# One score unit in every slot, and the first output row finished and measured ahead of the attention work

## The chip, the cores and the metric

The kernel runs on one core of one Trainium2 chip. The metric is device time in microseconds (us) of one execution, lower is better. The engines meant below are PE (matrix products), DVE and ACT (elementwise work), POOL (elementwise work too) and SP (issues the transfers).

## What is computed

Eight batches of 128 rows with 512 features go through a cross-attention layer and a feed-forward layer with low-rank experts, both with a residual. Cut to what matters:

```
q = layernorm(x) @ Wq + bq                    # 32 heads of 128, in 8 groups of 4
k, v = split(ctx @ Wkv + bkv)                 # 8 heads of 128, one for each group
x = x + (softmax(q @ k.T * 128**-0.5) @ v) @ Wo + bo
n = layernorm(x)
y = n @ W_base.T + b_base
alpha = softmax(log(prior[active] + 1e-12) + (n @ router_W.T + router_b)[active])
x = x + y + sum_e alpha[e] * 2.0 * (n @ lora_A[active[e]].T @ lora_B[active[e]].T)
```

## The kernel before

All is float32. Where a product needs more than one fast pass, each operand is split into a high part, rounded to the reduced form (fp32r), and a low part that holds the rest, and three matmuls are added: high by high, low by high, high by low. The scores are the exception: their operands stay f32, and `scores` issues four f32 matmuls, which the profile counts as eight records.

After a first stage, which makes keys and values, the work is a row of **slots** u = -8 .. 65. A **unit** v = 0 .. 63 is one group of four heads for one batch: v = 8g + b. `LAST` = 56 is the first unit of the last group. Every engine has its own program, written as a loop over the slots, and the engines meet only in semaphores; within an engine the order is that of the code. In slot u

- PE scores units ahead (`scored_in`), multiplies one or two pieces ("products", six matmuls each) of the queries of the next group, applies the probabilities of unit u+1 to the values (`attend`, three matmuls into `att_ps`), and multiplies unit u by its part of Wo (`project`, twelve matmuls into `out_ps`). Where a slot has one product or none, `projects_first` puts `project(u)` ahead of `attend(u+1)`. In each group of eight slots the first six have two products, the last two have one; in the last group, slots 53 to 56 have one.
- DVE makes the low half of the turned probabilities of unit u+1 (`pt_low`), the negated row maxima of unit u+3 (`maxes`), then stores product results, normalises unit u+3 (`normalise`: reciprocal, multiply), turns it in blocks (`turn_blocks`), adds unit u to its rows (`add_y`), and makes the low half of attention's result u+1 (`ot_low`).
- ACT copies the high halves (`store_pt`, `store_ot`), takes the exponentials of unit u+3 (`exps`), and stores and splits other tiles. POOL makes low halves of weights, and of the probabilities from unit 58 on.
- SP sends the turned blocks of unit u+3 to memory and reads them back in the turned layout (`swap_blocks`). The blocks written in slot u are read by ACT in slot u+2.

Before the change `scored_in` gives an odd slot u the units u+3 and u+4, and an even slot none.

From slot 56 on each batch of rows is finished: `add_y` adds the last group's part, `row_stats` and `row_aggr` measure mean and variance, `power` (POOL) makes the inverse root, `second_norm` (DVE) writes the normalised rows, and slot 57 + b on PE turns them (`turn_x2(b)`), multiplies by the low-rank and router weights (`lora_in(b)`), and slot 58 + b does the base product (`base_high`, `base_low`) and the rest (`turn_za`, `lora_out`). ACT's `turn_x2` copies the turned rows out of PSUM, for `lora_in`. `lora_weights` and `lora_select` in slots 55 and 57 are small matmuls that prepare weights.

## Time and profile before

| | before |
|---|---|
| median of 3 runs | 580.66 us (580.46 to 580.92) |
| time of the profiled execution | 580.63 us |
| its span, first to last instruction | 578.5 us |
| granted TensorE clock, mean | 0.999 of full speed |
| PE busy | 567.7 us of 578.5 |
| DVE, ACT, POOL busy | 373.0, 328.4, 285.2 us |

The time is that of the whole execution, the span lies within it. Matmuls overlap, so a row of the timeline may last 0.39 us while the next one starts 0.23 us later; PE's pace is read from the starts, and a wait of PE from the distance between two starts.

### The profile page before, as it was taken

The page shows a single profiled execution, that of the slowest core. Times are in us where ns is not written, and L with a number is a line of the kernel's source. Part 1 is how long each engine was busy: PE and PEld are TensorE (multiplying, and loading weights), DVE is VectorE, ACT ScalarE, POOL GpSimd, SP SyncE. Part 2 cuts the span into 40 slices and gives each one's busy share as a digit, 9 for nine tenths or more (in the row PEclk, how much of TensorE's full clock was granted, in tenths as well). Part 3 has the DMA queues.
Part 4 walks back from the last instruction along what each step waited for, and adds up shares of the span by engine and source line. Part 5 has one row for each costly group of instructions (what it writes and reads, how often), then busy time and mean ns, then how long its engine had stood idle before and what let it go on. Part 6 is the DMA issues. An engine that isn't in the chain of part 4 may idle for free.

```text
span 578.5 us, 8936 instructions
## 1 busy us (share of the span) xinstructions
PE 567.7 (98%) x2782; PEld 472.9 (82%) x2782; DVE 373.0 (64%) x655; ACT 328.4 (57%) x981; POOL 285.2 (49%) x296
## 2 busy tenths in 40 slices
PE   8999999999999999999999999999999999989997
PEld 7888888878887888888888888888888888868885
DVE  3973221366786777667776876686677667877654
ACT  6245476466647655566656466656655566644421
POOL 2467697554766474446424552645274313533331
PEclk9999999999999999999999999999999999999999
DMA  8977745446544553454445445544643546232301
GB/s 288 349 222 208 261 133 213 107 149 183 151 112 127 179 143 92 144 148 147 127 130 167 117 115 150 157 113 118 188 141 83 147 112 200 74 74 56 110 36 56
DMA packets 78258, 84.28 MB, mean 146 GB/s; under 512 B 8434, under 2 KB 51442, under 8 KB 77956
## 3 DMA queue, kind: packets, MB, share of 16 engines
q1 hardware_dynamic: 78212, 83.72, 49.1%
q8 instruction: 23, 0.38, 0.3%
q14 instruction: 23, 0.19, 0.1%
HBM read 54.33 MB, written 29.36 MB: 145 GB/s over the span
## 4 chain that ended last, share of the span: by engine, by line
PE 69%; DVE 5%; ACT 2%; POOL 1%; issue 1%; ACTq 0%; DVEq 0%
PE out_ps L1302 27%; PE score_ps L1276 8%; PE qx_ps L1212 4%; PE qx_ps L1213 4%; PE qx_ps L1214 4%; PE qy_ps L1214 3%; PE qy_ps L1212 3%; PE qy_ps L1213 3%; PE att_ps L1212 2%; PE att_ps L1214 2%; PE att_ps L1213 2%; PE qy_ps L1375 2%; ACT prob L806 1%; PE qy_ps L1382 1%; POOL wo_lo L564 1%
## 5 line engine op out<-in xcount | busy, mean ns | idle before, releaser
L806 ACT ACTIVATE prob<-score_ps,neg_max 128x128 f32<-128x128 f32 x256 | 90.7, 366 | 139.6 <-DVE neg_max L1046 139.6
L564 POOL TENSOR_TENSOR wq_lo<-sum_q,wq_hi 128x256 fp32r<-128x256 f32 x64 | 51.1, 806 | 113.4 <-ACT wq_hi L709 113.4
L1302 PE MATMUL out_ps<-wo_hi,ot_hi 128*128 128x512 f32 x224 | 87.9, 392 | 0.2 <-DVE ot_lo L1072 0.2
L1302 PE MATMUL out_ps<-wo_hi,ot_lo 128*128 128x512 f32 x224 | 87.6, 391 | 0.0
L1302 PE MATMUL out_ps<-wo_lo,ot_hi 128*128 128x512 f32 x224 | 87.2, 389 | 0.0
L564 POOL TENSOR_TENSOR wq_lo<-raw_q,wq_hi 128x256 fp32r<-128x256 f32 x48 | 42.0, 886 | 34.9 <-ACT wq_hi L709 34.9
L982 DVE TENSOR_TENSOR pt_lo<-pt_raw,pt_hi 128x512 fp32r<-128x512 f32 x58 | 54.2, 934 | 6.5 <-ACT pt_hi L709 6.1
L1072 DVE SCALAR_TENSOR_TENSOR ot_lo<-att_ps,bias_v,ot_hi 128x512 fp32r<-128x512 f32 x64 | 46.9, 734 | 11.7 <-ACT ot_hi L819 10.4
L819 ACT ACTIVATE ot_hi<-att_ps,bias_v 128x512 fp32r<-128x512 f32 x64 | 44.9, 702 | 16.1 <-PE att_ps L1214 16.0
L1081 DVE TENSOR_TENSOR y<-out_ps,y 128x512 f32<-128x512 f32 x64 | 43.3, 676 | 16.4 <-PE out_ps L1302 16.4
L806 ACT ACTIVATION_READ_ACCUMULATOR prob<-score_ps,neg_max 128x1 f32 x256 | 51.9, 203 | 0.0
L1212 PE MATMUL qx_ps<-xn_hi,wq_hi 128*128 128x512 f32 x128 | 51.3, 401 | 0.0
L1213 PE MATMUL qx_ps<-xn_lo,wq_hi 128*128 128x512 f32 x128 | 50.2, 392 | 0.0
L1302 PEld LDWEIGHTS out_ps<-wo_hi,ot_hi 128*128 128x128 f32 x224 | 42.1, 188 | 9.9 <-DVE ot_lo L1072 0.6
L1214 PE MATMUL qx_ps<-xn_hi,wq_lo 128*128 128x512 f32 x128 | 50.1, 392 | 0.0
L564 POOL TENSOR_TENSOR wo_lo<-raw_o,wo_hi 128x512 fp32r<-128x512 f32 x28 | 38.2, 1385 | 23.3 <-ACT wo_hi L709 23.3
L1302 PEld LDWEIGHTS out_ps<-wo_hi,ot_lo 128*128 128x128 f32 x224 | 42.0, 188 | 9.4
L1302 PEld LDWEIGHTS out_ps<-wo_lo,ot_hi 128*128 128x128 f32 x224 | 42.1, 188 | 9.2
L1059 DVE TENSOR_TENSOR prob<-prob,inv_sum 128x512 f32<-128x512 f32 x64 | 45.9, 718 | 2.2
L1067 DVE STREAM_TRANSPOSE turned<-prob 128x512 f32<-128x512 f32 x64 | 45.5, 712 | 2.2
L1057 DVE RECIPROCAL inv_sum<-exp_sum 128x4 f32<-128x4 f32 x64 | 11.2, 175 | 54.6 <-ACT prob L806 54.6
L709 ACT ACTIVATE pt_hi<-pt_raw 128x512 fp32r<-128x512 f32 x64 | 40.8, 638 | 5.1 <-DMA pt_raw<-pt_kept 3.9
(202 smaller groups left out, 1349.8 us busy)
## 6 DMA issues: line engine op xcount, KB each, us to landing
pt_kept<-turned SPq DMA_DIRECT2D x256, 64.0 KB, 1.8
pt_raw<-pt_kept SPq DMA_DIRECT2D x64, 256.0 KB, 2.7
raw_q<-in_wq SPq DMA_DIRECT2D x32, 256.0 KB, 3.4
raw_o<-in_wo SPq DMA_DIRECT2D x32, 256.0 KB, 3.3
v_kept<-vst SPq DMA_DIRECT2D x16, 256.0 KB, 4.5
k_kept<-kst SPq DMA_DIRECT2D x12, 256.0 KB, 3.5
ctx_raw<-in_ctx_t SPq DMA_DIRECT2D x8, 256.0 KB, 5.5
raw_v<-in_wv SPq DMA_DIRECT2D x8, 256.0 KB, 5.4
```

Of the source, the lines that this page charges most:

```text
L564: return nc.gpsimd.tensor_tensor(dst, a, b, ALU.subtract)
L806: last = nc.scalar.activation(prob[:, h, :], score_ps[:, par, h * P:(h + 1) * P], ACT.Exp, bias=neg_max[:, par, h:h + 1], accum_out=exp_su ...
L819: nc.scalar.activation(ot_hi[:, t % 2, :], att_ps[:, :], ACT.Identity, bias=bias_v[:, t // B:t // B + 1]).then_inc(othi_stored, 1)
L982: return nc.vector.tensor_tensor(dst, a, b, ALU.subtract)
L1059: nc.vector.tensor_tensor(prob[:, :, :], prob[:, :, :], inv_sum[:, par, :].unsqueeze(2).to_broadcast([P, H, P]), ALU.mult).then_inc(normed, 1)
L1067: nc.vector.transpose(turned_32[:, :, :, :].rearrange("p c h i -> p h c i"), prob[:, :, :].rearrange("p h (c j) -> p h c j", c=H)).then_in ...
L1072: nc.vector.scalar_tensor_tensor(ot_lo[:, t % 2, :], att_ps[:, :], bias_v[:, t // B:t // B + 1], ot_hi[:, t % 2, :].bitcast(F32), ALU.add, ...
L1212: nc.tensor.matmul(dst, s_hi, m_hi, start=start and i == 0, stop=False, skip_group_check=onto)
L1213: nc.tensor.matmul(dst, s_hi, m_lo, start=False, stop=False, skip_group_check=onto)
L1214: ins = nc.tensor.matmul(dst, s_lo, m_hi, start=False, stop=stop and i == n - 1, skip_group_check=onto)
L1276: ins = nc.tensor.matmul(score_ps[:, v % 2, h * P:(h + 1) * P], q, k_t[g % 2][:, b * P:(b + 1) * P], start=True, stop=True)
L1302: ins = nc.tensor.matmul(out_ps[:, :], s[:, par, cols], m, start=(h == 0 and i == 0), stop=(h == H - 1 and i == 2))
```

## The change

It has these parts.

1. `scored_in`: every slot u scores unit u+3 alone.
2. Slot 57 projects first as well (`projects_first`), and there PE turns the first normalised rows (`turn_x2(0)`) between `project(57)` and `attend(58)`. ACT copies these rows ahead of `store_ot(58)`.
3. In slot 56 DVE adds unit 56 to its rows and measures them (`first_stats`) and makes `ot_lo` of unit 57, all ahead of normalising unit 59; POOL's `power(0)` goes ahead of its `pt_low(58)`.
4. In slot -1 DVE makes `pt_low(1)` after it has normalised and turned unit 2, where it did so before.

No operation is added or left out.

```diff
--- before.py
+++ after.py
@@ -312,7 +312,7 @@
 
         def scored_in(u):
 
-            return [v for v in (u + 3, u + 4) if unit(v)] if u % 2 else []
+            return [u + 3] if unit(u + 3) else []
 
         def pt_early(t):
 
@@ -347,7 +347,7 @@
 
         def projects_first(u):
 
-            return u <= LAST and len(slot_products(u)) < 2
+            return u <= LAST + 1 and len(slot_products(u)) < 2
 
         def by_head(raw):
 
@@ -695,9 +695,11 @@
                     add_bo(BO_SLOTS.index(u))
                 if turn is not None:
                     x2_low(turn)
+                if u == LAST:
+                    power(0, 1, 5)
                 if unit(u + 2) and u >= LAST:
                     pt_low(u + 2)
-                if LAST <= u < UNITS:
+                if LAST < u < UNITS:
                     power(u - LAST, 1, 4 + u - LAST + 1)
                 for c in BASE_PARTS.get(u, ()):
                     base_low_part(c)
@@ -915,6 +917,10 @@
                     store_k(JOBS[n][1])
                 if u in VALUE_SLOTS:
                     values_high(VALUE_SLOTS[u])
+                if u == LAST + 1:
+                    act.wait_ge(az_done, 2)
+                    copy(az[:, :, :], qx_ps[:, 1, 0:C * (JR + E_ACT)].rearrange("p (c n) -> p c n", c=C)).then_inc(az_stored, 1)
+                    turn_x2(turn)
                 if unit(u + 1) and u != -1:
                     store_ot(u + 1)
                 for g_, i in slot_products(u):
@@ -922,10 +928,7 @@
                         high_q(NQ * g_ + i + RING)
                 for c in BASE_PARTS.get(u, ()):
                     base_high_part(c)
-                if u == LAST + 1:
-                    act.wait_ge(az_done, 2)
-                    copy(az[:, :, :], qx_ps[:, 1, 0:C * (JR + E_ACT)].rearrange("p (c n) -> p c n", c=C)).then_inc(az_stored, 1)
-                if turn is not None and u < UNITS:
+                if turn is not None and LAST + 1 < u < UNITS:
                     turn_x2(turn)
                 if u == LAST - 3:
                     act.wait_ge(base_in, 16)
@@ -1157,9 +1160,14 @@
                 dve.wait_ge(bsel_hi, 3)
                 minus(b_stack[rows, :], qy_ps[rows, 1, :], b_stack[rows, :].bitcast(F32)).then_inc(bsel_stored, 1)
 
+            def first_stats(u):
+
+                dve.wait_ge(y_added, u + 1)
+                row_stats(0, 0)
+                row_aggr(0, 1, B)
+
             for u in ALL_SLOTS:
                 turn, mix = ffn_batches(u)
-                late = u % B == 0
                 if unit(u + 1) and pt_early(u + 1):
                     pt_low(u + 1)
                 if unit(u + 3):
@@ -1167,16 +1175,20 @@
                 for g, i in slot_products(u):
                     if ORDER[g][i][1] not in SUM_X:
                         store_qy(g, i)
-                if u == -1:
-                    pt_low(1)
+                if u == LAST:
+                    add_y(u)
+                    first_stats(u)
+                    ot_low(u + 1)
                 if unit(u + 3):
                     normalise(u + 3)
                     turn_blocks(u + 3)
-                if unit(u) and projects_first(u):
+                if u == -1:
+                    pt_low(1)
+                if unit(u) and projects_first(u) and u != LAST:
                     add_y(u)
                 if mix is not None:
                     za_low(mix)
-                if unit(u + 1):
+                if unit(u + 1) and u != LAST:
                     ot_low(u + 1)
                 if u == LAST - 3:
                     bias_rows()
@@ -1184,12 +1196,12 @@
                     b_low()
                 if unit(u) and not projects_first(u):
                     add_y(u)
-                if LAST <= u < UNITS:
+                if LAST < u < UNITS:
                     dve.wait_ge(y_added, u + 1)
                     row_stats(u - LAST, u - LAST)
                 if turn is not None:
                     gate_logits(turn)
-                if LAST <= u < UNITS:
+                if LAST < u < UNITS:
                     row_aggr(u - LAST, 1, B + u - LAST)
                 if mix is not None:
                     dve.wait_ge(ffn_done, mix + 1)
@@ -1410,9 +1422,11 @@
                     job(n)
                 if unit(u) and projects_first(u):
                     project(u)
+                if u == LAST + 1:
+                    turn_x2(turn)
                 if unit(u + 1):
                     attend(u + 1)
-                if turn is not None and u < UNITS:
+                if turn is not None and LAST + 1 < u < UNITS:
                     turn_x2(turn)
                 if mix is not None and u < UNITS:
                     turn_za(mix)
```

PE at the border of slots 9 and 10 (units 12 and 13). `score_ps` rows are scores, `out_ps` rows are `project`, `qx_ps` rows a product. Before, the end of slot 9's predecessor, then both units:

```order
L1302 MATMUL out_ps<-wo_lo,ot_hi 128x512
L1302 MATMUL out_ps<-wo_hi,ot_lo 128x512
L1276 MATMUL score_ps<-k_odd,q_two_odd 128x128 [waits exped,qy_stored]
L1276 MATMUL score_ps<-k_odd,q_two_odd 128x128 x3
L1276 MATMUL score_ps<-k_odd,q_two_odd 128x128 [waits exped]
L1276 MATMUL score_ps<-k_odd,q_two_odd 128x128 x3
L1212 MATMUL qx_ps<-xn_hi,wq_hi 128x512 [waits qx_stored,wq_lo_done]
L1213 MATMUL qx_ps<-xn_lo,wq_hi 128x512
```

and the start of slot 10, with no scores:

```order
L1302 MATMUL out_ps<-wo_lo,ot_hi 128x512
L1302 MATMUL out_ps<-wo_hi,ot_lo 128x512
L1212 MATMUL qx_ps<-xn_hi,wq_hi 128x512 [waits qx_stored,wq_lo_done]
L1213 MATMUL qx_ps<-xn_lo,wq_hi 128x512
L1214 MATMUL qx_ps<-xn_hi,wq_lo 128x512
```

After, slot 9 has unit 12 alone:

```order
L1314 MATMUL out_ps<-wo_hi,ot_lo 128x512
L1288 MATMUL score_ps<-k_odd,q_two_odd 128x128 [waits exped,qy_stored]
L1288 MATMUL score_ps<-k_odd,q_two_odd 128x128 x3
L1224 MATMUL qx_ps<-xn_hi,wq_hi 128x512 [waits qx_stored,wq_lo_done]
L1225 MATMUL qx_ps<-xn_lo,wq_hi 128x512
```

and unit 13 stands at the start of slot 10:

```order
L1314 MATMUL out_ps<-wo_hi,ot_lo 128x512
L1288 MATMUL score_ps<-k_odd,q_two_odd 128x128 [waits exped]
L1288 MATMUL score_ps<-k_odd,q_two_odd 128x128 x3
L1224 MATMUL qx_ps<-xn_hi,wq_hi 128x512 [waits qx_stored,wq_lo_done]
L1225 MATMUL qx_ps<-xn_lo,wq_hi 128x512
L1226 MATMUL qx_ps<-xn_hi,wq_lo 128x512
```

Four f32 matmuls moved from one border between `out_ps` and `qx_ps` to the next one.

DVE in slot -1, where `pt_lo` is that of unit 1 and `inv_sum`, `prob`, `turned` are those of unit 2. Before:

```order
L1095 SCALAR_TENSOR_TENSOR q_two_even<-qy_ps,q_two_even 128x512 [waits qx_stored,q_done] x2
L982 TENSOR_TENSOR pt_lo<-pt_raw,pt_hi 128x512 [waits pthi_stored]
L1057 RECIPROCAL inv_sum<-exp_sum 128x4 [waits exped]
L1059 TENSOR_TENSOR prob<-prob,inv_sum 128x512 [waits inverted]
L1067 STREAM_TRANSPOSE turned<-prob 128x4x4x32 [waits pt_out,normed]
L1072 SCALAR_TENSOR_TENSOR ot_lo<-att_ps,bias_v,ot_hi 128x512 [waits othi_stored]
```

After:

```order
L1098 SCALAR_TENSOR_TENSOR q_two_even<-qy_ps,q_two_even 128x512 [waits qx_stored,q_done] x2
L1060 RECIPROCAL inv_sum<-exp_sum 128x4 [waits exped]
L1062 TENSOR_TENSOR prob<-prob,inv_sum 128x512 [waits inverted]
L1070 STREAM_TRANSPOSE turned<-prob 128x4x4x32 [waits pt_out,normed]
L985 TENSOR_TENSOR pt_lo<-pt_raw,pt_hi 128x512 [waits pthi_stored]
L1075 SCALAR_TENSOR_TENSOR ot_lo<-att_ps,bias_v,ot_hi 128x512 [waits othi_stored]
```

The `pt_lo` row moved from ahead of the reciprocal to behind the block transpose; `ot_lo` of unit 0 follows in both.

DVE in slot 56. `y` and `stats` are the rows of the first batch, `q_one<-y` is `second_norm(0)`, `ot_lo` is unit 57's, and the three rows from `inv_sum` on are unit 59's. Before:

```order
L1095 SCALAR_TENSOR_TENSOR q_two_odd<-qy_ps,q_two_odd 128x512 [waits qx_stored,q_done]
L1057 RECIPROCAL inv_sum<-exp_sum 128x4 [waits exped]
L1059 TENSOR_TENSOR prob<-prob,inv_sum 128x512 [waits inverted]
L1067 STREAM_TRANSPOSE turned<-prob 128x4x4x32 [waits pt_out,normed]
L1081 TENSOR_TENSOR y<-out_ps,y 128x512 [waits projected]
L1072 SCALAR_TENSOR_TENSOR ot_lo<-att_ps,bias_v,ot_hi 128x512 [waits othi_stored]
L994 BN_STATS stats<-y 128x6 [waits y_added]
L999 BN_AGGR mean_rstd<-stats 128x2 [waits stats_done]
L1002 TENSOR_SCALAR mean_rstd<-mean_rstd 128x1 [waits aggr_done]
L1006 TENSOR_SCALAR q_one<-y,mean_rstd 128x512 [waits rstd_done]
L1046 TENSOR_REDUCE neg_max<-score_ps 128x4 [waits scored]
```

After:

```order
L1098 SCALAR_TENSOR_TENSOR q_two_odd<-qy_ps,q_two_odd 128x512 [waits qx_stored,q_done]
L1084 TENSOR_TENSOR y<-out_ps,y 128x512 [waits projected]
L997 BN_STATS stats<-y 128x6 [waits y_added]
L1002 BN_AGGR mean_rstd<-stats 128x2 [waits stats_done]
L1005 TENSOR_SCALAR mean_rstd<-mean_rstd 128x1 [waits aggr_done]
L1075 SCALAR_TENSOR_TENSOR ot_lo<-att_ps,bias_v,ot_hi 128x512 [waits othi_stored]
L1060 RECIPROCAL inv_sum<-exp_sum 128x4 [waits exped]
L1062 TENSOR_TENSOR prob<-prob,inv_sum 128x512 [waits inverted]
L1070 STREAM_TRANSPOSE turned<-prob 128x4x4x32 [waits pt_out,normed]
L1009 TENSOR_SCALAR q_one<-y,mean_rstd 128x512 [waits rstd_done]
L1049 TENSOR_REDUCE neg_max<-score_ps 128x4 [waits scored]
```

The three rows of unit 59 moved behind the sum, the statistics and `ot_lo`; the norm still stands last, ahead of unit 60's maxima.

PE in slot 57, from `lora_select` on. `qx_ps<-ident` rows are `turn_x2(0)`, `az` rows `lora_in(0)`. Before:

```order
L1344 MATMUL qy_ps<-raw_q,sel_r 96x512 [waits qy_stored]
L1212 MATMUL att_ps<-pt_hi,v_hi_odd 128x512 [waits otlo_stored,ptlo_stored]
L1213 MATMUL att_ps<-pt_lo,v_hi_odd 128x512
L1214 MATMUL att_ps<-pt_hi,v_lo_odd 128x512
L1242 MATMUL qx_ps<-ident,q_one 128x128 [waits qx_stored,rows_normed]
L1242 MATMUL qx_ps<-ident,q_one 128x128 x3
L1302 MATMUL out_ps<-xn_hi,ot_hi 128x512 [waits y_added,otlo_stored]
```

After, from the last matmul of `project(57)` on:

```order
L1314 MATMUL out_ps<-xn_hi,ot_lo 128x512
L1254 MATMUL qx_ps<-ident,q_one 128x128 [waits qx_stored,rows_normed]
L1254 MATMUL qx_ps<-ident,q_one 128x128 x3
L1224 MATMUL att_ps<-pt_hi,v_hi_odd 128x512 [waits otlo_stored,ptlo_stored]
L1225 MATMUL att_ps<-pt_lo,v_hi_odd 128x512
L1226 MATMUL att_ps<-pt_hi,v_lo_odd 128x512
L1368 MATMUL qx_ps<-az,q_first 128x36 [waits az_stored,x2t_stored]
L1368 MATMUL qx_ps<-az,q_first 128x36 x3
L1288 MATMUL score_ps<-k_odd,q_two_odd 128x128 [waits exped]
L1288 MATMUL score_ps<-k_odd,q_two_odd 128x128 x3
L1387 MATMUL qy_ps<-xn_hi 128x512 [waits x2hi_stored,wb_lo_done]
```

`project(57)` moved ahead of both, `attend(58)` behind `turn_x2(0)`, and unit 61's scores now stand between `lora_in(0)` and the base product.

## Rows read from the trace of the kernel before

**Rows 1.** The page: span, and busy time of PE

```profile
span 578.5 us, 8936 instructions
PE 567.7 (98%) x2782; PEld 472.9 (82%) x2782; DVE 373.0 (64%) x655; ACT 328.4 (57%) x981; POOL 285.2 (49%) x296
```

**Rows 2.** Timeline of PE, slot 27: start us, length us, instruction, count

```profile
303.08 1.95 PE L1276 MATMUL score_ps<-k_odd,q_two_odd 128*128 128x128 f32 x16
304.79 0.48 PE L1212 MATMUL qx_ps<-xn_hi,wq_hi 128*128 128x512 f32 x1
305.10 0.39 PE L1213 MATMUL qx_ps<-xn_lo,wq_hi 128*128 128x512 f32 x1
305.33 0.40 PE L1214 MATMUL qx_ps<-xn_hi,wq_lo 128*128 128x512 f32 x1
```

**Rows 3.** Timeline, start of the even slot 38: PE's first matmul, DVE's maxima

```profile
379.20 0.39 PE L1212 MATMUL qy_ps<-xn_hi,wq_hi 128*128 128x512 f32 x1
...
380.63 0.68 DVE L1046 TENSOR_REDUCE neg_max<-score_ps 128x4 f32<-128x512 f32 x1
```

**Rows 4.** Timeline, slot 32: DVE's low half, and `attend(33)` on PE

```profile
338.38 0.94 DVE L982 TENSOR_TENSOR pt_lo<-pt_raw,pt_hi 128x512 fp32r<-128x512 f32 x1
...
339.38 0.50 PE L1212 MATMUL att_ps<-pt_hi,v_hi_even 128*128 128x512 f32 x1
```

**Rows 5.** Timeline, slots -1 and 0: DVE, and `attend(1)` on PE

```profile
117.96 0.69 DVE L1095 SCALAR_TENSOR_TENSOR q_two_even<-qy_ps,q_two_even 128x512 f32<-128x512 f32 x1 [0.68 <-PE qy_ps L1214]
...
119.37 0.69 DVE L982 TENSOR_TENSOR pt_lo<-pt_raw,pt_hi 128x512 fp32r<-128x512 f32 x1 [0.72 <-ACT pt_hi L709]
...
121.55 0.71 DVE L1072 SCALAR_TENSOR_TENSOR ot_lo<-att_ps,bias_v,ot_hi 128x512 fp32r<-128x512 f32 x1
```

```profile
120.96 0.39 PE L1214 MATMUL qy_ps<-xn_hi,wq_lo 128*128 128x512 f32 x1
122.40 0.47 PE L1212 MATMUL att_ps<-pt_hi,v_hi_even 128*128 128x512 f32 x1 [1.06 <-DVE ot_lo L1072]
```

**Rows 6.** Timeline, slot 8: `attend(9)`, POOL's weights, last head of `project(8)`

```profile
177.00 0.50 PE L1212 MATMUL att_ps<-pt_hi,v_hi_odd 128*128 128x512 f32 x1 [0.39 <-DVE pt_lo L982]
...
177.50 2.55 POOL L564 TENSOR_TENSOR wo_lo<-raw_o,wo_hi 128x512 fp32r<-128x512 f32 x2
...
180.11 0.50 PE L1302 MATMUL out_ps<-wo_hi,ot_hi 128*128 128x512 f32 x1
```

**Rows 7.** Timeline, slot 54: last matmul of the product, first of `project(54)`

```profile
486.94 0.39 PE L1214 MATMUL qy_ps<-xn_hi,wq_lo 128*128 128x512 f32 x1
...
487.51 0.50 PE L1302 MATMUL out_ps<-wo_hi,ot_hi 128*128 128x512 f32 x1 [0.18 <-DVE ot_lo L1072]
```

**Rows 8.** Timeline, slots 56 to 58: first matmuls of the parts, and DVE

```profile
500.98 0.50 PE L1302 MATMUL out_ps<-xn_hi,ot_hi 128*128 128x512 f32 x1 [0.46 <-DVE ot_lo L1072]
...
505.32 0.18 DVE L1057 RECIPROCAL inv_sum<-exp_sum 128x4 f32<-128x4 f32 x1 [0.97 <-ACT prob L806]
...
509.88 0.55 DVE L1006 TENSOR_SCALAR q_one<-y,mean_rstd 128x512 f32<-128x512 f32 x1 [0.68 <-POOL mean_rstd L588]
...
510.48 0.65 PE L1242 MATMUL qx_ps<-ident,q_one 128*128 128x128 f32 x4 [1.10 <-DVE q_one L1006]
...
513.87 1.08 PE L1356 MATMUL qx_ps<-az,q_first 128*128 128x36 f32 x8
...
518.99 0.66 PE L1242 MATMUL qx_ps<-ident,q_one 128*128 128x128 f32 x4 [0.52 <-DVE q_one L1006]
```

**Rows 9.** Timeline: blocks turned on DVE, read back by ACT, units 35 and 58

```profile
343.67 0.71 DVE L1067 STREAM_TRANSPOSE turned<-prob 128x512 f32<-128x512 f32 x1
...
350.19 0.63 ACT L709 ACTIVATE pt_hi<-pt_raw 128x512 fp32r<-128x512 f32 x1
...
498.99 0.71 DVE L1067 STREAM_TRANSPOSE turned<-prob 128x512 f32<-128x512 f32 x1
...
506.39 0.63 ACT L709 ACTIVATE pt_hi<-pt_raw 128x512 fp32r<-128x512 f32 x1 [0.53 <-DMA pt_raw<-pt_kept]
```

## Prediction, made before the changed kernel ran

> **What bounds the kernel now.** I read the page first, then the list of PE's waits, then the timeline of PE from start to start, since matmul rows overlap. PE is busy 567.7 of 578.5 us [rows 1], and between slots 9 and 52 its starts follow each other at 0.23 us with no gap in any slot but those named below. So DVE's, ACT's and POOL's idle time is worth nothing there: what counts is what PE issues, and the few places where it waits. There are four: the start of the attention work [rows 5], slot 8 [rows 6], slots 54 and 56 [rows 7, 8], and the first normalised rows in slots 57 and 58 [rows 8]. The reader should see in rows 5 that the distance between two starts (1.44 us, where 0.23 is the pace) says more than the idle time in brackets (1.06), because a matmul's end is modelled.
>
> **The change, part by part.** The sum is made against the profiled execution's 580.63 us, which is 2.1 us more than its span and stands 0.03 under the median of the runs, 580.66; I take them as equal. What a measurement of this kernel can tell from no change is about 0.2%, 1.16 us.
>
> *Splitting the scores.* Sixteen f32 records take 304.79 - 303.08 = 1.71 us, 0.107 each, so one unit takes 0.855 and both kernels pay that 64 times. But the first fp32r matmul behind them keeps the next one waiting 0.31 us, against 0.23 for the one after [rows 2]: 0.08 to 0.09 for each change from f32 to fp32r, at every border of this sort, with none the other way. Before there are 32 groups of scores, after there are 64: 32 new borders, at the even slots -2 to 60. Two cost nothing: in slot 58 `lora_in(0)` (f32) stands ahead of the scores, so the change was paid already, and in slot 56 PE waits anyway for `ot_lo(56)` [rows 8], which unit 58's chain sets, not the scores. 30 x 0.085 = **+2.6 us** (2.4 to 2.7 at the ends of the reading).
>
> The Trainium skill, "TensorE: Matmul & The Clock Gate", section "Back-to-back issue gap", gives the distance of two matmuls from the columns alone, N/2.4 + 2.5 ns, some 216 ns for 512. This trace disagrees behind f32 work, where it shows 310 ns [rows 2]; by that form this term would be nought.
>
> *Can DVE keep up with scores that come later in even slots?* In slot 38 DVE starts the maxima 1.43 us after PE's first matmul of the slot [rows 3], and in the other even slots later still (2.6 in slot 32, by the order behind `pt_lo` there [rows 4]). One unit's scores end about 0.9 + 0.2 us after the slot's start. So the maxima do not wait for them: DVE comes to them late because of its own queue, as in odd slots. Behind the maxima are ACT's exponentials, the normalising, the turning, SP's transfers, and in DVE's queue `ot_lo` and `add_y`; none moves against its slot. Two-product slots become 7.1 us each where they were 6.2 and 8.0. The read-back needs 5.8 us from the end of the block transpose to `pt_hi` at the best (344.38 to 350.19), 6.7 in the last group (499.70 to 506.39) [rows 9]; it has nearly two slots. I take no new wait, bounded below by this nothing and above by the rival on DVE.
>
> *Slots 0, 16, 24, 32, 40, 48, and `attend`.* In slot 32 `attend(33)` starts at 339.38, just as `pt_lo` ends at 339.32, and its first matmul lasts 0.50 instead of 0.39 [rows 4]: a touch of waiting costs 0.1. The same stands in slots 16, 24, 40 and 48, and in slot 2. With scores ahead, PE comes 0.94 us later to these, DVE at most a few tenths. Six times 0.1 = **-0.6** (0 to -0.6).
>
> *The start.* `attend(1)` waits for `ot_lo(0)`: 1.44 - 0.23 = 1.21 us, and 0.08 more on its first matmul [rows 5]. DVE's queue there: product stored by 118.65, `pt_lo(1)` waits 0.72 for ACT until 119.37, and unit 2's three steps follow, though their exponentials are long done; `ot_lo(0)` starts at 121.55. Moved, the three steps (120.06 to 121.55, 1.5 us) fill that hole. Slot -1 also has one unit of scores less, so that its products, `attend(0)` and `pt_hi(1)` come some 0.77 earlier: three steps from 117.95 to 119.45, `pt_lo(1)` to 120.15, `ot_lo(0)` to 120.9. PE, with two borders more, comes to `attend(1)` at 120.96 + 0.23 + 0.17 = 121.36. The wait is gone: **-1.3** (-0.6 if only the reordering counts).
>
> *Slot 8.* `attend(9)` is 0.55 late for `pt_lo` and `project(8)`'s last head 0.21 late for POOL's `wo_lo`, which ends at 180.05, each with 0.11 of refill [rows 6]: 0.97 in all. PE now gets there 0.09 later counted from slot 7, while POOL's work hangs on ACT's copy in slot 7 and comes only about 0.3 earlier. So most of it comes back as POOL's: I take **-0.4** (-0.1 to -0.97).
>
> *Slot 54.* `project(54)` starts 0.57 behind the matmul before it, 0.34 over the pace, and pays 0.11 of refill [rows 7]. With 0.94 us of scores ahead it is covered: **-0.45** (or 0 if DVE falls back as much).
>
> *Slots 56 to 58.* Counted from `project(56)` at 500.98 [rows 8]. PE without waits: projection 2.9, `attend(57)` 0.7, one unit of scores 0.86, the small weights 2.05, so `project(57)` starts at 507.5, ends at 510.4; the turned rows take 0.4, `attend(58)` 0.8, to 511.6. DVE: before, nine instructions from the reciprocal at 505.32 to the norm's end at 510.43 last 4.5 us without their waits. After, they start with the sum behind `project(56)`, at 504.1, and end near 508.9. The power is ready by then, as it is started before POOL's low half. So `turn_x2(0)` no longer waits (1.10 idle before, 1.26 by the starts), and unit 60's maxima start 1.4 earlier. ACT then needs maxima 0.7, exponentials 1.4, az 0.2, the copy 0.6: `lora_in(0)` at 511.8 instead of 513.87. But unit 61's 0.86 now stands behind it: base product 513.6 to 516.4, `attend(59)` to 517.1. `turn_x2(1)` needs POOL: unit 59 turned at 508.35, 6.1 us of transfer (between the two of rows 9), ACT 0.65, POOL's low half 1.3, power 0.6, norm 0.55: 517.6, against 518.99. What is late next is `lora_in(1)`, whose chain begins with unit 61's maxima behind that norm, and moves with it. **-1.3** (-0.8 with 6.7 us of transfer, -0.5 if also ACT's queue slips; at most -2.6, when the three waits of this stretch vanish).
>
> Moving POOL's low half behind the power costs it 0.6 us, hidden by `project(57)`, now ahead of `attend(58)`; uncovered it would cost that 0.6. ACT's earlier copy delays `ot_hi(58)`, which `project(58)` needs only in slot 58.
>
> Sum: 2.6 - 0.6 - 1.3 - 0.4 - 0.45 - 1.3 = **-1.4 us**: 580.63 - 1.4 = **579.2 us**. With all ends bad for the change (+2.7 - 0.6 - 0.1 - 0.5) it is 582.1, with all good (+2.4 - 0.6 - 1.3 - 0.97 - 0.45 - 2.6) 577.1.
>
> **The rivals.**
> 1. *The savings are half given back.* The freed places are chains, and each has a second link: POOL in slot 8, ACT's copies in 57, the transfer in 58. With nothing in slots 8 and 54 and 0.5 in 56 to 58: 2.6 - 0.6 - 1.3 - 0.5 = +0.2, so 580.8. For it: every wait here had a follower within 1 us. Against: the start is the largest, and its chain leaves 0.5 us.
> 2. *Slower: DVE's queue in slots 8g and 8g+1.* There `pt_lo` ends 2.7 us after the slot's start [rows 4] and will be needed at 0.94 + 2.76 = 3.7. DVE's and ACT's serial loop (low half, maxima, exponentials, two stores, normalising, turning, `ot_lo`, sum) is about 7.0 us long, the slot 7.1, where before a short slot was followed by one of 8.0 in which DVE caught up. If `pt_lo` falls behind by 1.0 us, `attend` waits, and does so in each group: 0.3 and 0.1 of refill, seven times, 2.8 us, to 582.0. For it: `pt_lo` lasts 0.69 in one place and 0.94 in another [rows 4, 5]. The Trainium skill, "GPSIMD Engine Reference", "Specifications", says that POOL shares SBUF interfaces with DVE and contends with DVE instructions of two SBUF inputs, which `pt_lo` is; the trace agrees in that it is long where POOL runs. Against: a 1.0 us margin.
> 3. *A new border costs nothing*: PE's next matmul would follow at 0.23 us, whatever came before. Then only the savings count, 580.63 - 4.0 = 576.6. Against it stands every border of the trace [rows 2]. The rule of the Trainium skill's page on TensorE, above, would have it so.
>
> **How the numbers follow.** My forecast 0.54, alone 578.5 to 580.2; rival 1 0.28 (580.2 to 581.6); rival 2 0.14 (581.6 to 583.5); rival 3 0.04. Cut off 0.04 below and about half of rival 2 above, and a little more on both sides: the range is 578.3 to 582.0. Faster by over 0.2% is below 579.5: two thirds to three quarters of my own case, 0.40, all of rival 3, and a little of rival 1: 0.46. Slower, above 581.8: 0.13. The rest, 0.41, is no change.
>
> **What would show it.** Right: `attend(1)` 0.23 us behind the matmul before it; 0.31 us behind each of the 64 groups of scores; no idle bracket of PE in slots 54, and in 57 ahead of the turned rows; `turn_x2(1)` about 1.3 us earlier against `project(56)`. Wrong: PE idle with `<-DVE pt_lo` or `ot_lo` in slots 8g, 8g+1 or 8g+7 (rival 2), or `wo_lo` and `ot_lo` still named in slots 8 and 54 (rival 1). The prediction fails if a wait repeats in each group, since seven of 0.2 us outweigh it.

## The result, and the profile after

The changed kernel takes 576.34 us (576.07, 576.60, 575.36 and 576.63 in four runs) where the kernel before, beside it, took 580.62: a ratio of 0.9921 (95% interval 0.9905 to 0.9937), 0.8% faster. Measured again among the experiments it was 575.67 against 581.04, 0.9909 (0.9892 to 0.9925). The prediction was 579.2, with a range that began at 578.3: the direction was right, the gain came out three times as large as forecast (4.3 us for 1.4), and the time lies near rival 3's 576.6.

The profiled execution of the changed kernel took 576.60 us. From its page, as in [rows 1]:

```profile
span 574.5 us, 8936 instructions
PE 566.9 (99%) x2782; PEld 474.9 (83%) x2782; DVE 369.2 (64%) x655; ACT 328.9 (57%) x981; POOL 288.6 (50%) x296
```

**The border.** Timeline of PE at the start of slot 28, which now has unit 31's scores, to be laid beside the sixteen records of [rows 2]:

```profile
301.84 1.05 PE L1288 MATMUL score_ps<-k_odd,q_two_odd 128*128 128x128 f32 x8
302.64 0.48 PE L1224 MATMUL qx_ps<-xn_hi,wq_hi 128*128 128x512 f32 x1
302.96 0.39 PE L1225 MATMUL qx_ps<-xn_lo,wq_hi 128*128 128x512 f32 x1
303.19 0.40 PE L1226 MATMUL qx_ps<-xn_hi,wq_lo 128*128 128x512 f32 x1
```

Read it by starts. Eight f32 records take 302.64 - 301.84 = 0.80 us, and the second fp32r matmul comes 0.32 after the first. One unit from its first record to the second fp32r matmul: 1.12 us. Two units in [rows 2]: 1.71 + 0.31 = 2.02. Two groups of one are 2 x 1.12 = 2.24, less the 0.23 that the second fp32r matmul takes anyway in the slot that had no scores: 2.01. Splitting cost nothing, although 0.09 over the pace stands behind every one of the groups, as forecast. The reason is in the 0.80: half of 1.71 is 0.855. The last f32 record is followed by the fp32r matmul 0.03 us later, where records within the group stand 0.11 apart (both read from single records, the same behind all groups from slot 9 to 52). What the border takes behind the switch it has given back ahead of it.

**The start.** Timeline of slots -1 and 0, against [rows 5]: DVE's three steps of unit 2, `pt_lo(1)`, `ot_lo(0)`, and PE's last product matmul and `attend(1)`:

```profile
119.43 0.18 DVE L1060 RECIPROCAL inv_sum<-exp_sum 128x4 f32<-128x4 f32 x1 [0.20 <-ACT prob L808]
119.64 0.69 DVE L1062 TENSOR_TENSOR prob<-prob,inv_sum 128x512 f32<-128x512 f32 x1
120.36 0.71 DVE L1070 STREAM_TRANSPOSE turned<-prob 128x512 f32<-128x512 f32 x1
...
121.00 0.65 DVE L985 TENSOR_TENSOR pt_lo<-pt_raw,pt_hi 128x512 fp32r<-128x512 f32 x1
...
121.57 0.74 DVE L1075 SCALAR_TENSOR_TENSOR ot_lo<-att_ps,bias_v,ot_hi 128x512 fp32r<-128x512 f32 x1
...
122.42 0.39 PE L1226 MATMUL qy_ps<-xn_hi,wq_lo 128*128 128x512 f32 x1
122.65 0.39 PE L1224 MATMUL att_ps<-pt_hi,v_hi_even 128*128 128x512 f32 x1
```

`attend(1)` follows at the pace, 0.23, where it took 1.44. The hole of 0.72 ahead of `pt_lo` is gone.

**Slots 8 and 54.** Timeline of slot 8, then of slot 54, against [rows 6] and [rows 7]:

```profile
176.32 2.55 POOL L564 TENSOR_TENSOR wo_lo<-raw_o,wo_hi 128x512 fp32r<-128x512 f32 x2
...
176.51 0.39 PE L1224 MATMUL att_ps<-pt_hi,v_hi_odd 128*128 128x512 f32 x1
...
179.26 0.39 PE L1314 MATMUL out_ps<-wo_hi,ot_hi 128*128 128x512 f32 x1
```

```profile
485.36 0.40 PE L1226 MATMUL qy_ps<-xn_hi,wq_lo 128*128 128x512 f32 x1
485.60 0.39 PE L1314 MATMUL out_ps<-wo_hi,ot_hi 128*128 128x512 f32 x1
```

No bracket stands on PE's rows. POOL's two `wo_lo` end at 178.87, 0.39 ahead of the last head that needs them, where they had ended at 180.05 with PE waiting. PE, counted without its waits, comes at the same time as before: 180.11 less the 0.86 that it had waited in this slot by then is 179.25, and it is 179.26 now. POOL comes 1.18 earlier. Where POOL's 1.18 us come from stands in slot 7, where DVE makes the low half of unit 8 while POOL adds a bias to rows. Before, then after:

```profile
169.07 1.29 POOL L583 TENSOR_TENSOR y<-y,bo_all 128x512 f32<-128x512 f32 x1
169.13 1.77 DVE L982 TENSOR_TENSOR pt_lo<-pt_raw,pt_hi 128x512 fp32r<-128x512 f32 x1
```

```profile
168.91 0.82 DVE L985 TENSOR_TENSOR pt_lo<-pt_raw,pt_hi 128x512 fp32r<-128x512 f32 x1
169.14 1.74 POOL L583 TENSOR_TENSOR y<-y,bo_all 128x512 f32<-128x512 f32 x1
```

DVE's row had started 0.06 us behind POOL's and lasted 1.77; now it starts 0.23 ahead and lasts 0.82. DVE's maxima behind it come 1.17 earlier (170.83, then 169.66), and with them ACT's exponentials, its copy of the weights, and POOL's `wo_lo`.

**Slots 56 to 58**, against [rows 8]:

```profile
498.68 0.50 PE L1314 MATMUL out_ps<-xn_hi,ot_hi 128*128 128x512 f32 x1 [0.22 <-DVE ot_lo L1075]
...
504.76 1.45 POOL L564 TENSOR_TENSOR pt_lo<-pt_raw,pt_hi 128x512 fp32r<-128x512 f32 x1 [0.53 <-ACT pt_hi L711]
...
505.74 0.76 DVE L1009 TENSOR_SCALAR q_one<-y,mean_rstd 128x512 f32<-128x512 f32 x1
...
508.08 0.60 PE L1254 MATMUL qx_ps<-ident,q_one 128*128 128x128 f32 x4
...
509.36 1.08 PE L1368 MATMUL qx_ps<-az,q_first 128*128 128x36 f32 x8
...
515.07 0.66 PE L1254 MATMUL qx_ps<-ident,q_one 128*128 128x128 f32 x4 [0.17 <-DVE q_one L1009]
```

`turn_x2(0)` waits for nothing; `turn_x2(1)` comes 515.07 - 498.68 = 16.39 us behind `project(56)`, where it came 18.01 behind.

**The first stage.** Here the changed kernel's profile is worse, in code that the change doesn't touch. PE's first job, from the 4th matmul on, in the profile before and then in the one after:

```profile
7.54 0.52 PE L1212 MATMUL score_ps<-wv_hi,ctx_hi 128*128 128x512 f32 x1
7.90 0.40 PE L1213 MATMUL score_ps<-wv_lo,ctx_hi 128*128 128x512 f32 x1
8.13 0.40 PE L1214 MATMUL score_ps<-wv_hi,ctx_lo 128*128 128x512 f32 x1
```

```profile
7.64 0.63 PE L1224 MATMUL score_ps<-wv_hi,ctx_hi 128*128 128x512 f32 x1
8.07 0.63 PE L1225 MATMUL score_ps<-wv_lo,ctx_hi 128*128 128x512 f32 x1
8.50 0.63 PE L1226 MATMUL score_ps<-wv_hi,ctx_lo 128*128 128x512 f32 x1
```

Matmuls follow each other at 0.43 us and not at 0.23, and do so until 11.06, where before it ended at 7.54. This is the spacing of TensorE's lower level, 1.2 GHz: in the drop shown in the last section the same spacing stands beside a granted clock of 0.57. (Here the profile gives 1.00 for both, but its record of the clock begins only at 11.13 us, and at 7.81 before; the time ahead of the record is counted as full.) All the work behind comes later by it: the first product of the queries starts 1.49 us later. Over the sixteen profiled executions that start lies between 84.09 and 85.75 us, and at 84.27 and 85.67 in two executions of one kernel, so this is chance, and it hides 1.5 us of the gain in this one profile. The experiments are therefore read from that product on.

### The profile page after: what moved, and what is told of

The parts are those of the page before. It is cut to its first block, busy times and chain, and to the rows that moved or that the text cites. A ratio compares the mean times of both kernels' runs of the same rounds, so it can differ in the third digit from the quotient of the medians.

```text
span 574.5 us, 8936 instructions
## 1 busy us (share of the span) xinstructions
PE 566.9 (99%) x2782; PEld 474.9 (83%) x2782; DVE 369.2 (64%) x655; ACT 328.9 (57%) x981; POOL 288.6 (50%) x296
## 4 chain that ended last, share of the span: by engine, by line
PE 93%; DVE 4%; ACT 1%; DMA 1%; issue 1%; POOL 0%; SPq 0%; DVEq 0%; ACTq 0%
PE out_ps L1314 29%; PE score_ps L1288 9%; PE qx_ps L1226 5%; PE qx_ps L1225 5%; PE qx_ps L1224 5%; PE att_ps L1224 4%; PE att_ps L1226 4%; PE att_ps L1225 4%; PE qy_ps L1226 4%; PE qy_ps L1225 4%; PE qy_ps L1224 4%; PE score_ps L1224 2%; PE score_ps L1225 2%; PE score_ps L1226 2%; PE qy_ps L1387 2%; PE out_ps L1226 1%
## 5 line engine op out<-in xcount | busy, mean ns | idle before, releaser
L564 POOL TENSOR_TENSOR wq_lo<-sum_q,wq_hi 128x256 fp32r<-128x256 f32 x64 | 53.3, 839 | 116.1 <-ACT wq_hi L711 116.0
L985 DVE TENSOR_TENSOR pt_lo<-pt_raw,pt_hi 128x512 fp32r<-128x512 f32 x58 | 50.4, 868 | 6.0 <-ACT pt_hi L711 5.6
L1224 PE MATMUL qx_ps<-xn_hi,wq_hi 128*128 128x512 f32 x128 | 53.0, 414 | 0.0
L1049 DVE TENSOR_REDUCE neg_max<-score_ps 128x4 f32<-128x512 f32 x64 | 43.5, 680 | 2.5 <-PE score_ps L1288 2.5
```

The costliest lines, as they stand in the source:

```text
L564: return nc.gpsimd.tensor_tensor(dst, a, b, ALU.subtract)
L985: return nc.vector.tensor_tensor(dst, a, b, ALU.subtract)
L1224: nc.tensor.matmul(dst, s_hi, m_hi, start=start and i == 0, stop=False, skip_group_check=onto)
```

## The experiments

**The table.** Each row is one profiled execution. The columns are microseconds between starts on PE: the first product of the queries, `attend(8)`, `attend(11)`, `attend(53)`, `project(56)`, and the end of DVE's last instruction; the output's transfer, 2.5 us in every execution, is left out. Where odd slots score two units, 0.81 us of scores stand in the first column that stand in the second elsewhere.

```
kernel                     to att(8) to att(11) to att(53) to proj(56) to end     sum
before                         88.93      18.64     284.11       25.22  75.06  491.95
changed                        86.60      18.49     283.51       24.50  73.37  486.47
changed, again                 86.62      18.49     283.49       24.49  73.75  486.85
scores only                    87.48      18.49     283.49       24.50  74.79  488.75
scores only, again             87.08      18.49     283.54       24.50  73.77  487.39
scores and pt_low(1)           86.64      18.49     283.49       25.18  74.43  488.24
all but the scores             88.08      18.63     284.03       25.21  74.64  490.59
39 borders more                86.67      18.52     283.91       24.50  74.31  487.90
without part 2                 86.61      18.49     283.49       24.50  73.47  486.56
without part 3                 86.63      18.49     283.49       24.49  74.69  487.80
scores ahead of lora_in        86.61      18.49     283.49       24.50  74.03  487.13
lora_weights(0) later          87.03      18.49     283.53       25.06  73.48  487.58
three orders more              86.64      18.49     283.49       24.12  72.81  485.55
the first of the three         86.63      18.49     283.49       24.12  74.01  486.74
the second                     86.95      18.49     283.49       24.49  73.37  486.80
the third                      86.63      18.49     283.49       24.50  73.06  486.17
```

The middle columns repeat to 0.05 us where the order is the same. The others do not: two executions of the scores-only kernel differ by 0.4 us in the first column and by 1.0 in the last. The kernel before has one profile, so a difference from it of a few tenths in these columns says little.

**The changed kernel again.**

> The changed kernel once more, for the size of the effect on another day and for its first stage. In the first profile of the changed kernel the first product of the queries stood 1.49 us later than before, though nothing ahead of it was changed. If that was chance (the clock granted at the start), the distance is another one here, and the time falls to about 575.2 us where it is nought. If it comes from the change, the first product is 1.5 us late again and the time is 576.3 us.

Measured: 575.67 us (five runs, 575.16 to 577.22), ratio 0.9909 (0.9892 to 0.9925). The first product starts 0.20 us later than in the profile before, not 1.49. The late start of the first profile was chance; from that product on the change is worth 491.95 - 486.85 = 5.1 us here and 5.5 in the first profile, both against the one profile of the kernel before.

**The scores alone.**

```diff
-            return [v for v in (u + 3, u + 4) if unit(v)] if u % 2 else []
+            return [u + 3] if unit(u + 3) else []
```

> The kernel before with the first part of the change alone: every slot scores unit u+3. Theory A (as predicted: each new border from f32 to fp32r costs 0.085 us on top of the scores' own time): +2.6 for 30 borders, -0.6 for attend in slots 2 to 48, -0.6 of the start, -0.4 in slot 8, -0.45 in slot 54: 581.2 us. Theory B (a border costs nothing in all, since the last f32 record is followed by the fp32r matmul after 0.03 us instead of 0.11): the same without the 2.6, and slot 8's wait gone whole (-0.97): about 578.0 us.

Measured: 577.57 us, ratio 0.9940 (0.9928 to 0.9953), a clear gain where theory A had a loss. Theory A is out: from the first product on 3.2 us are gained (4.6 in the second execution, below), and nothing is paid at the borders. In the table it equals the changed kernel from `attend(8)` to `project(56)`. The waits of slot 8 are gone whole. What this execution does pay are two waits outside those columns: `attend(4)` comes 0.3 us late for DVE's `pt_lo`, with 0.1 behind it, and `attend(58)` 1.35 late for POOL's.

**Everything but the scores.** `scored_in` of before in the changed kernel.

> The changed kernel with the old scored_in (odd slots two units, even slots none), so parts 2 to 4 alone. Both theories on the border agree here: the start -0.6 to -1.3, slots 56 to 58 -1.3 to -1.6, so 577.7 to 578.7 us. What it adds: if this and the run with the first part alone make up the whole gain of 4.3 us, the parts do not help each other; if slots 56 to 58 need the single unit of scores to gain, this one stays above 579.3 us.

Measured: 579.31 us, ratio 0.9963 (0.9950 to 0.9975). The waits of slots 8, 54 and 56 stay, and of the tail's 1.3 to 1.7 us only 0.4 is gained; with 0.85 at the start that makes 491.95 - 490.59 = 1.36 us for parts 2 to 4 by themselves. The median misses the expected 577.7 to 578.7, but four of the nine runs lie at 577.8 to 578.4 and five at 579.3 to 580.2, and the profile is of one of the five. In it POOL's low half of unit 58 starts 0.17 us ahead of DVE's multiply for unit 59, which then lasts 1.64 us where it takes 0.69; unit 59 is turned 1 us later, and `attend(59)` waits 1.10. So that slots 56 to 58 need the single scores to gain is not shown: the one profiled execution had this collision, and the faster four were not profiled. At the start either edit alone takes most of the wait: `attend(1)` comes 0.92 us earlier with the scores alone, 0.81 with the order alone, 1.24 with both.

**39 borders more.** The direct test of the disputed price. In the changed kernel each unit's scores are cut in two, and the projection's last head stands between:

```diff
+                    if h == H - 1 and halved(u + 1):
+                        scores(u + 4, (0, 1))
...
-                    scores(v)
+                    scores(v, (2, 3) if halved(u) else range(H))
```

> The changed kernel with 39 borders more: in 39 slots the scores' heads 0 and 1 are issued ahead of the last head (three fp32r matmuls) of the projection before, heads 2 and 3 where they were. Theory A: 39 x 0.085 = 3.3 us more than the changed kernel, 579.6 us. Theory B: no difference, 576.3 us within 0.4. In the trace each group of four f32 records is followed by a first fp32r matmul after which the next one comes at 0.32 us under both theories; they differ in the distance from the last fp32r matmul ahead of the group to the second one behind it.

Measured: 577.16 us, ratio 0.9933 (0.9921 to 0.9945). That is 1.5 us above the changed kernel's 575.67 beside it, where A wanted 3.3 and B nothing; the two intervals overlap, and the trace says more. Timeline of PE at the border of slots 9 and 10:

```profile
192.37 0.39 PE L1320 MATMUL out_ps<-wo_hi,ot_lo 128*128 128x512 f32 x1
192.59 0.61 PE L1288 MATMUL score_ps<-k_odd,q_two_odd 128*128 128x128 f32 x4
192.96 0.48 PE L1320 MATMUL out_ps<-wo_hi,ot_hi 128*128 128x512 f32 x1
193.27 0.40 PE L1320 MATMUL out_ps<-wo_lo,ot_hi 128*128 128x512 f32 x1
193.50 0.39 PE L1320 MATMUL out_ps<-wo_hi,ot_lo 128*128 128x512 f32 x1
193.74 0.60 PE L1288 MATMUL score_ps<-k_odd,q_two_odd 128*128 128x128 f32 x4
194.10 0.48 PE L1224 MATMUL qx_ps<-xn_hi,wq_hi 128*128 128x512 f32 x1
194.41 0.39 PE L1225 MATMUL qx_ps<-xn_lo,wq_hi 128*128 128x512 f32 x1
```

Four records take 0.37 and 0.36 us, not half of 0.80: the short last interval comes once in each group. Between `attend(11)` and `attend(53)`, where 31 such cuts lie, the kernel is 0.41 us longer, 0.013 us for each, where theory A wanted 0.085. The rest of its 1.1 to 1.4 us is in the tail, which differs by as much between two executions of one kernel. Here too POOL's low half of unit 58 started 0.17 us ahead of DVE's multiply for unit 59, which lasted 1.64 us.

**Which part serves the first normalised rows.** Two runs undo part 2 (PE's and ACT's order in slot 57) and part 3 (DVE's and POOL's order in slots 56 and 57) in the changed kernel.

```diff
# without part 2
-            return u <= LAST + 1 and len(slot_products(u)) < 2
+            return u <= LAST and len(slot_products(u)) < 2
...
-                if u == LAST + 1:
-                    turn_x2(turn)
                 if unit(u + 1):
                     attend(u + 1)
# without part 3
-                if u == LAST:
-                    power(0, 1, 5)
...
-                if u == LAST:
-                    add_y(u)
-                    first_stats(u)
-                    ot_low(u + 1)
...
```

> The changed kernel without part 2: in slot 57 attend(58) and turn_x2(0) stand ahead of project(57) again, as does ACT's old order. Measured from project(56) to the end, the changed kernel takes 73.4 to 73.7 us, the kernel before 75.05, the kernel with the scores alone 74.8. Theory X, PE's order makes the gain: attend(58) waits for POOL's low half of unit 58, as it did with the scores alone (1.35 us there), and about 0.6 longer since the power now stands ahead of it; 75.0 to 75.4 us, 577.4 us in all. Theory Y, as predicted, DVE's and POOL's earlier norm makes it: turn_x2(0) finds its rows ready and 1.0 us of the gain stays, 74.0 us, 576.2 in all.

> The changed kernel without part 3: DVE and POOL in slots 56 and 57 in the old order, PE's project(57) still first. Theory X, PE's order makes the gain: with the scores alone the turned rows start 8.9 us behind project(56), and PE comes to them 9.4 us behind it when project(57) is first, so nothing waits: 73.4 to 73.7 us from project(56) to the end, 575.7 us in all. Theory Y, the earlier norm makes it: turn_x2(0) waits about 1 us, 74.7 us, 576.9 in all.

Measured: without part 2 576.13 us, ratio 0.9920 (0.9903 to 0.9938), tail 73.47, as the whole change. Without part 3 576.58, 0.9919 (0.9905 to 0.9932), tail 74.69, 0.9 to 1.3 longer. The ratios can't tell them apart, the traces, one for each, do: theory X is out. Without part 2 PE does wait for POOL's low half of unit 58:

```profile
505.33 0.50 PE L1223 MATMUL att_ps<-pt_hi,v_hi_odd 128*128 128x512 f32 x1 [0.93 <-POOL pt_lo L564]
...
506.13 0.60 PE L1253 MATMUL qx_ps<-ident,q_one 128*128 128x128 f32 x4
```

but with the turned rows 8.5 us behind `project(56)` and not 9.4, and `project(57)` behind them as cover for `lora_in(0)`, nothing is lost. Without part 3, `lora_in(0)` waits:

```profile
509.46 1.08 PE L1362 MATMUL qx_ps<-az,q_first 128*128 128x36 f32 x8 [1.29 <-ACT q_first L709]
```

Two more runs have neither part.

> The kernel before with parts 1 and 4, the scores and the low half of unit 1, without parts 2 and 3. Up to project(56) it is the changed kernel: 413.1 us from the first product of the queries to project(56). From there to the end: the changed kernel takes 73.4 to 73.7 us, the scores-only kernel took 74.8, in an execution whose granted clock stood at 0.52 between 507 and 510 us behind a wait of 1.35. If that drop belongs to the wait (theory X), it comes again: 74.8 us. If it was chance (theory Y), the tail without it is about 1.3 us shorter, 73.5 us, and parts 2 and 3 are worth next to nothing once scores stand in every slot.

> The scores-only kernel once more, for a third execution of the same tail. The same two theories: 74.8 us from project(56) to the end with a granted clock of about 0.5 behind the wait for POOL's low half of unit 58, or 73.5 us with a clock of 1.0.

Measured: 577.15 us, ratio 0.9934 (0.9917 to 0.9950), with parts 1 and 4, and 577.64 in a single run with the scores alone. Tails of 74.4 and 73.8 us, both at a granted clock of 1.00. So the drop to 0.52 does not belong to the wait (theory X out), and theory Y had the tail 0.3 to 0.9 too short. In the slower of the two POOL's low half of unit 58 started 6.55 us behind `project(56)`, in the faster 5.23: it waits for ACT's copy of unit 58's blocks. By these tails parts 2 and 3 together are worth 0.0 to 1.1 us, from execution to execution, and part 2 without part 3 costs 0.3 to 0.9; by the ratios (0.9934 without them, 0.9921 and 0.9909 with them) they are worth 0.8 to 1.5 us, with intervals that overlap. The exact worth stays open. Up to `project(56)` the first of the two was 0.7 us slower than expected, in slots 54 to 56.

**Two attempts on the waits that are left.**

```diff
# scores ahead of lora_in, units 61 and 62
+                    if v not in EARLY:
+                        scores(v)
...
+                if u + 4 in EARLY:
+                    scores(u + 4)
                 if turn is not None:
                     lora_in(turn)
# lora_weights(0) later
-                if u == LAST - 1:
+                if u == LAST:
                     lora_weights(0)
```

> The changed kernel, and units 61 and 62 are scored at the end of slots 57 and 58, ahead of lora_in(0) and lora_in(1), instead of at the start of slots 58 and 59. PE waits 0.15 to 0.54 us ahead of lora_in(0) and 0.68 ahead of lora_in(1) in the changed kernel; 0.8 us of scores fill each. If the chain behind lora_in(0) has that slack, -0.7 to -1.2 us: 575.0 us. Rival: lora_in(0) comes 0.3 to 0.6 later, and the wait ahead of lora_in(1), whose releaser hangs on it, comes back: no difference, 575.9 us.

> The changed kernel, and lora_weights(0) stands in slot 56 instead of slot 55, 1.3 us of small f32 matmuls between the scores and the product, ahead of project(56). In the changed kernel project(56) waits 0.38 us for the low half of attention's result 56 and pays 0.1 behind it. If that chain starts in slot 55 and keeps its time, the 1.3 us cover it: -0.5 us, 575.5 us. Rival: slot 55 loses the same 1.3 us of cover, and its own project or the chain behind it waits instead: no difference or up to 0.5 slower.

Measured: 576.12 us, ratio 0.9913 (0.9898 to 0.9929), and 576.81, 0.9922 (0.9906 to 0.9938). Neither gains by more than the runs differ. In the first, `lora_in(0)` and `lora_in(1)` no longer wait, but `attend(59)` comes 1.23 us over the pace, for POOL's low half of unit 59. That is neither the rival's mechanism nor lost cover: as many scores stand ahead of `attend(59)` as before. POOL's row starts 15.06 us behind `project(56)` and not 13.91, because the collision of the two runs above happened here as well:

```profile
504.39 1.27 POOL L564 TENSOR_TENSOR pt_lo<-pt_raw,pt_hi 128x512 fp32r<-128x512 f32 x1
504.56 1.65 DVE L1062 TENSOR_TENSOR prob<-prob,inv_sum 128x512 f32<-128x512 f32 x1
```

What this edit is worth without it stays open. In the second, `project(55)` waits 0.84 us in place of `project(56)`'s 0.38, as its rival said: moving work of PE moved the hole.

**Three orders of DVE more.** Here the late instruction is brought forward, not PE's cover moved.

```diff
+                if u == LAST - 1:
+                    add_y(u)
+                    ot_low(u + 1)
+                if mix == 0:
+                    za_low(mix)
                 if unit(u + 3):
                     turn_blocks(u + 3)
...
-                if u == LAST + 1:
-                    b_low()
...
                     row_aggr(u - LAST, 1, B + u - LAST)
+                if u == LAST + 1:
+                    b_low()
```

> The changed kernel with three orders of DVE more: in slot 55 the block transpose of unit 58 stands behind add_y(55) and ot_low(56); in slot 57 b_low stands behind row_aggr(1); in slot 58 za_low(0) stands between normalise(61) and its block transpose. Each aims at one wait of PE left in the changed kernel: 0.38 and 0.11 us ahead of and behind the first matmul of project(56), 0.37 ahead of turn_x2(1), 0.68 ahead of lora_in(1). If each goes alone and nothing follows it: -1.5 us, 84 to 85 us less noise; from the first product of the queries to the end 485.1 us, where the changed kernel has 486.5 and 486.9. Rival: the waits hand on to the next link (POOL's low half of unit 58, which starts 1.3 us later, and attend(59)'s), and half of it comes back: 486.0 us.

(In its third sentence the words "84 to 85 us less noise" are a slip and mean nothing.)

Measured: 574.52 us (six runs, 573.97 to 576.09), ratio 0.9894 (0.9877 to 0.9912), the fastest kernel of the study, 1.1% under the kernel before; 485.55 us from the first product on, between the two theories. The parts alone, one run each:

> The first of the three alone. If project(56) waits for DVE's queue, it comes 0.4 to 0.5 us earlier, counted from attend(53), and its wait is gone. If unit 58 is then late, attend(58) waits for POOL's low half behind turn_x2(0), and the 0.5 comes back there.

> The second alone: b_low (0.68 us of DVE) behind the aggregation in slot 57. turn_x2(1) waits 0.37 us in the changed kernel for the norm of the second batch. If b_low is what holds it, the wait falls to at most 0.1; if POOL's low half of unit 59, which ends 0.5 us before the power starts, holds it, only 0.2 is gained.

> The third alone: za_low(0) 0.7 us sooner, ahead of the block transpose of unit 61. The wait ahead of lora_in(1), 0.68 us, falls to 0.1 or less and the end comes 0.6 us earlier. Rival: ACT's copy of the turned rows, which ends 0.8 us before PE's wait does in the changed kernel, is the next link, and 0.2 us stay.

The first (575.49 us) takes the wait of `project(56)` away, 0.38 and 0.10 us, and all of it comes back: `lora_in(0)` waits 0.93. The second (575.91 us) does next to nothing, 0.30 of wait where the two profiles of the changed kernel have 0.33 and 0.37: POOL holds it, as its rival said. The third (575.25 us) takes the 0.68 away; `lora_in(1)` starts 9.3 us behind `lora_in(0)` instead of 9.9, and 0.3 of the 0.6 comes back by `lora_in(3)`. The timeline of that place in the changed kernel's second profile, and in the third edit's:

```profile
517.97 0.29 DVE L985 TENSOR_TENSOR za_stack<-qx_ps,za_stack 32x128 fp32r<-32x128 f32 x1
...
518.36 1.05 PE L1368 MATMUL qx_ps<-az,q_first 128*128 128x36 f32 x8 [0.52 <-issue]
```

```profile
517.21 0.29 DVE L985 TENSOR_TENSOR za_stack<-qx_ps,za_stack 32x128 fp32r<-32x128 f32 x1
...
517.66 0.98 PE L1371 MATMUL qx_ps<-az,q_first 128*128 128x36 f32 x8
```

The bracket names "issue", but the last of what `lora_in(1)` needs is DVE's low half of `za`, which ended 0.1 us ahead of PE's start. With that row 0.8 us sooner, PE's row has no bracket.

## Why the prediction missed

The step that failed is the first of the sum, **splitting the scores**: "30 x 0.085 = +2.6 us". Measured: 0.0 for each pair of groups, 0.013 for a border in the run with 39 more. The 0.085 behind the switch was real and is found behind every group. But the base it was added to, 1.71 us for sixteen records and "0.855 for one unit", was a mean over a stretch that already held the border's other half, a last interval of 0.03 instead of 0.11. One interval was compared with its neighbour, and the interval on the other side of the switch was not looked at. The rows to decide it were in the profile before: 1.71 + 0.31 = 2.02 us, and 16 x 0.111 + 0.23 = 2.01, so a border costs 0.01 us over f32 records at their own spacing.

Rival 3, given 0.04, was the case: a border costs nothing in all, and only the savings count. The wording of the rival, that the next matmul would follow at 0.23, is still wrong; it follows at 0.32. That its time, 576.6, came out so close is partly luck: it counted on savings of 4.05 us, and they were 5.1 and 5.5, of which the late start took 1.5 in the profiled run. The Trainium skill, "TensorE: Matmul & The Clock Gate", section "Back-to-back issue gap", gives, for a matmul by itself, 512/2.4 + 2.5, about 216 ns; the trace has 226 to 231 ns within fp32r work and 318 behind f32. So the interval behind the switch is not what that form makes of it, while in the sum over the border the trace is on its side: the switch adds nothing.

The other steps, by the two profiles of the changed kernel:

- **DVE keeps up**: right. No wait for `pt_lo` or `ot_lo` stands in any slot from 9 to 53. Rival 2 did not happen. In slot 3 two of the other kernels with single scores had one wait of 0.3 us for `pt_lo`, once each.
- **Touches of waiting**, predicted -0.6: 284.11 - 283.51 = 0.60 in five groups, and slot 2. Right.
- **The start**, -1.3: 1.24 measured.
- **Slot 8**, mis-sized: -0.4 taken, -1.0 measured (18.64 to 18.49 with 0.81 more of scores in it). I let POOL's `wo_lo` come 0.3 us earlier. It came 1.18 earlier. DVE's `pt_lo` of unit 8, counted from the first record of slot 7's scores, starts 0.28 earlier (168.91 - 167.17 where it was 169.13 - 167.11), about what I had taken; but with that it starts ahead of POOL's sum, and it is 0.95 us shorter. The short form stands in all fourteen profiles with single scores, the long one in the two without. I had priced the dependence and not the collision.
- **Slot 54**, -0.45: right. But the wait of `project(56)`, which I left out as set by the chain, shrank too: 25.22 to 24.50, 0.72 for both, 0.27 for this one.
- **Slots 56 to 58**, -1.3: 1.31 and 1.69 in two profiles. The size was right, the reasons only in part: without parts 2 and 3 the tails are 74.4 and 73.8, and 74.8 where the clock dropped, so the single scores alone bring 0.3 to 1.3 of it; DVE's and POOL's order keeps 0.9 to 1.3 us once part 2 is there; and PE's new order, to which I gave equal weight, adds nothing in the one profile without it.

Savings predicted 4.05, measured 5.1 and 5.5; cost predicted 2.6, measured none. The measured median lies 4.3 and 5.4 us under the kernel before in the two comparisons, the first with a late start in the profiled run.

## What to carry to other kernels

Price a switch between two kinds of instruction by the distance from the last plain interval ahead of it to the first plain one behind it; a slow interval on one side may be paid back on the other, and an average over the group already holds one of the two. Before pricing an order by its dependences, list the pairs of wide two-input instructions on DVE and POOL that start within a few tenths of each other: which of them is first can be worth a microsecond to all that follows. Bring the late instruction forward in its own queue; cover taken from one wait of PE uncovered another in the run that tried it.
